# Store sizes, first additions and first row copies of a binarized 3x3 convolution

## The diff under test

The stores become 1, 1, then fifteen of 2 blocks, eight of 4, three of 8, then 2, 2, 2, 1, 1 (33 stores instead of 32). The additions of blocks 2 to 7 take one block each instead of two (blocks 0 and 1 were already single). VectorE copies the `rows` of pieces 1 and 2 (blocks 1, and 2 to 3) itself; GpSimd did. `LEADS` changes to match, with a lead of 3 from block 5 on. Four more matmuls of zeros stand behind the sum of load 5.

```
--- before.py
+++ after.py
@@ -20,20 +20,22 @@
 
 LOADS = (8,) + (16,) * 4 + (8, 4, 4, 4, 2, 1, 1)
 SIGNS = (1, 1) + (2,) * 7 + (4,) * 20
-STEPS = (1, 1) + (2,) * 46 + (1, 1)
-STORES = (1, 1) + (2,) * 19 + (8,) * 6 + (2, 2, 2, 1, 1)
+ADDS = (1,) * 8 + (2,) * 43 + (1, 1)
+STORES = (1, 1) + (2,) * 15 + (4,) * 8 + (8,) * 3 + (2, 2, 2, 1, 1)
 
 LATE = 3
 WHOLE = 2
 
 
+
+DVE_ROWS = 3
 POOL_ROWS = 16
 
 
-LEADS = (2,) * len(STEPS)
-
-
-WARM = {6: 5, 7: 4, 8: 4}
+LEADS = (1, 2, 0, 2) + (3,) * (len(ADDS) - 4)
+
+
+WARM = {5: 4, 6: 5, 7: 4, 8: 4}
 WARM_LAST = 9
 
 
@@ -61,7 +63,7 @@
     F32, BF16, FP8, I32 = mybir.dt.float32, mybir.dt.bfloat16, mybir.dt.float8e4, mybir.dt.int32
     ACT, ALU, AX = mybir.ActivationFunctionType, mybir.AluOpType, mybir.AxisListType
     loads, signs = spans(LOADS), spans(SIGNS)
-    steps = spans(STEPS)
+    adds, stores = spans(ADDS), spans(STORES)
     early = len(loads) - LATE
     with ExitStack() as stack:
         sbuf = lambda name, shape, dt: stack.enter_context(nc.sbuf_tensor(name, shape, dt))
@@ -142,9 +144,9 @@
 
         def rows_are_copied(i):
 
-            if i == 0:
-                return dve_rows, 1
-            return (pool_rows, i) if i < POOL_ROWS else (act_rows, i + 1 - POOL_ROWS)
+            if i < DVE_ROWS:
+                return dve_rows, i + 1
+            return (pool_rows, i + 1 - DVE_ROWS) if i < POOL_ROWS else (act_rows, i + 1 - POOL_ROWS)
 
         block = stack.enter_context(nc.Block())
 
@@ -155,8 +157,8 @@
                 columns = slice(GROUP_COLS + first * W if j else 0, GROUP_COLS + end * W)
                 sp.dma_start(matrix_and_image[:, columns], x[:, columns]).then_inc(loaded[j], 16)
             sp.dma_start(raw_weights[:], weights).then_inc(weights_in, 16)
-            for first, end in spans(STORES):
-                sp.wait_ge(added, next(g for g, (_, last) in enumerate(steps) if end <= last) + 1)
+            for first, end in stores:
+                sp.wait_ge(added, next(g for g, (_, last) in enumerate(adds) if end <= last) + 1)
                 sp.dma_start(out[:, first * W:end * W], image[:, first * W:end * W]).then_inc(stored, 16)
             sp.wait_ge(stored, 16 * len(STORES))
 
@@ -177,15 +179,14 @@
                                            ALU.is_gt, ALU.subtract).then_inc(weights_signed, 1)
 
             def copy_piece(i):
-                if i == 0:
-                    dve.wait_ge(signed, 1)
-                    nc.vector.tensor_copy(*rows(0)).then_inc(dve_rows, 1)
-                elif i == 1:
-
-                    dve.wait_ge(signed, 2)
+                if i < DVE_ROWS:
+                    dve.wait_ge(signed, i + 1)
+                    nc.vector.tensor_copy(*rows(i)).then_inc(dve_rows, 1)
+                if i == 1:
+
                     dve.wait_ge(dve_rows, 1)
                     nc.vector.tensor_copy(*below(1)).then_inc(below_copied, 1)
-                else:
+                elif i:
                     dve.wait_ge(*rows_are_copied(i - 1))
                     dve.wait_ge(*rows_are_copied(i))
                     if i == 2:
@@ -195,7 +196,7 @@
 
 
             piece = 0
-            for g, (first, end) in enumerate(steps):
+            for g, (first, end) in enumerate(adds):
                 while piece < len(signs) and signs[piece][0] <= end + LEADS[g]:
                     copy_piece(piece)
                     piece += 1
@@ -243,7 +244,7 @@
             pool.wait_ge(zeroed, 4)
             for i in range(len(signs)):
                 pool.wait_ge(signed, i + 1)
-                if 0 < i < POOL_ROWS:
+                if DVE_ROWS <= i < POOL_ROWS:
                     nc.gpsimd.tensor_copy(*rows(i)).then_inc(pool_rows, 1)
                 nc.gpsimd.tensor_copy(*above(i)).then_inc(pool_above, 1)
 
@@ -273,10 +274,10 @@
 
 
             pe.wait_ge(weights_signed, 1)
-            for g, (first, end) in enumerate(steps):
+            for first, end in adds:
                 if end > BANKS:
 
-                    pe.wait_ge(added, next(h for h, (_, last) in enumerate(steps) if end - BANKS <= last) + 1)
+                    pe.wait_ge(added, next(h for h, (_, last) in enumerate(adds) if end - BANKS <= last) + 1)
                 for k in range(first, end):
                     piece = next(i for i, (_, last) in enumerate(signs) if k < last)
                     if k == signs[piece][0]:
```

## The program it belongs to

```
x: (8, 32, 384, 384) float32      W: (32, 32, 3, 3) float32

g  = x split into 16 groups of 2 channels
n  = (g - mean(g)) / sqrt(var(g) + 1e-5)       # mean and variance over 2 x 384 x 384
out = x + conv2d(sign(n), sign(W), stride 1, padding 1)
```

## Baseline

| what | value |
|---|---|
| median of 3 runs | 129.31 us |
| profiled execution: own time, span | 129.73 us, 127.7 us (cores 125.0 to 127.7) |
| busy: PE, DVE, ACT, POOL | 60.1, 71.8, 61.8, 21.2 us |
| L204 additions | 50, 43.8 us |
| L194 `below` copies | 27, 9.6 us |
| first addition starts; last addition ends | 66.01 us; near 115.6 us |
| addition of blocks 30, 31 ends (chain) | 82.54 us |
| addition of blocks 38, 39 ends (chain) | 86.80 us |
| addition of blocks 46, 47 ends (chain) | 91.71 us |
| stores issued by SyncE | 32, from 66.57 us to 116.2 us |

### Profiler output for the unedited kernel

How to read it: one execution, slowest core, us unless ns; L and a number is a source line. 1 busy time by engine, 2 the same in 40 slices (tenths; PEclk the granted TensorE clock), 3 DMA queues, 4 the chain that set the end, 5 groups by cost and what they waited for, 6 DMA issues and landing times.

```text
span 127.7 us, 1624 instructions; the slowest of 8 cores (125.0 to 127.7 us)
## 1 busy us (share of the span) xinstructions
PE 60.1 (47%) x618; PEld 37.5 (29%) x618; DVE 71.8 (56%) x92; ACT 61.8 (48%) x67; POOL 21.2 (17%) x53
## 2 busy tenths in 40 slices
PE   0001000100100100168879999999999999990000
PEld 0001000100100100143437565656666666650000
DVE  0004007209109019543659999999999999992000
ACT  4004008008008017443699999999999980000000
POOL 3000000000000000000078677532133130000000
PEclk9999999999999999999999999999999999999555
DMA  3999999999999999999105999999599999999970
GB/s 88 325 293 285 316 331 354 323 331 339 331 339 346 323 327 302 360 331 293 57 3 191 356 380 344 329 348 349 206 404 367 354 331 344 358 331 359 328 241 20
DMA packets 6487, 38.11 MB, mean 298 GB/s; under 512 B 720, under 2 KB 1616, under 8 KB 4944
## 3 DMA queue, kind: packets, MB, share of 16 engines
q1 hardware_dynamic: 6480, 38.01, 87.7%
HBM read 19.14 MB, written 18.87 MB: 298 GB/s over the span
## 4 chain that ended last, share of the span: by engine, by line
DVE 36%; DMA 32%; SPq 16%; issue 3%; ACT 2%; PE 2%; DVEq 0%; POOL 0%
DMA matrix_and_image<-x_pieces 32%; DVE matrix_and_image L204 30%; SPq L156 16%; DVE win_b L194 5%; ACT win_b L230 2%; PE psum L296 1%; DVE sums L170 0%; DVEq L66 0%; PE psum L270 0%; POOL win_a L247 0%; ACT scaled_totals L220 0%; DVEq L193 0%
## 5 line engine op out<-in xcount | busy, mean ns | idle before, releaser
L296 PE MATMUL psum<-win_a,sign_weights 128*64 128x384 fp8e4 x288 | 48.8, 328 | 1.0 <-DVE win_b L194 0.8
L296 PE MATMUL psum<-win_b,sign_weights 128*64 128x384 fp8e4 x288 | 48.8, 328 | 0.0
L170 DVE TENSOR_REDUCE sums<-matrix_and_image 128x1 f32<-128x3072 f32 (+3 forms) x11 | 20.9, 1898 | 41.6 <-DMA matrix_and_image<-x_pieces 41.4
L204 DVE TENSOR_TENSOR matrix_and_image<-psum,matrix_and_image 128x768 f32<-128x768 f32 (+1 forms) x50 | 43.8, 909 | 0.2 <-PE psum L296 0.2
L230 ACT ACTIVATE win_b<-matrix_and_image,minus_mean 128x1536 fp8e4<-128x1536 f32 (+2 forms) x29 | 37.4, 1346 | 0.0
L215 ACT ACTIVATE psum<-matrix_and_image 128x3072 f32<-128x3072 f32 (+3 forms) x11 | 17.3, 1571 | 41.6 <-DMA matrix_and_image<-x_pieces 41.5
L296 PEld LDWEIGHTS psum<-win_a,sign_weights 128*64 128x64 bf16 x288 | 29.5, 109 | 19.0 <-DVE win_b L194 5.9
L266 PE MATMUL psum<-sums,matrix_and_image 128*128 128x2 f32 x18 | 4.8, 338 | 53.1 <-DVE sums L170 53.1
L296 PEld LDWEIGHTS psum<-win_b,sign_weights 128*64 128x64 bf16 x288 | 29.5, 109 | 0.0
L248 POOL COPY win_a<-win_b 32x384 int32<-32x384 int32 (+3 forms) x29 | 13.5, 464 | 79.3 <-ACT win_b L230 78.5
L266 PEld LDWEIGHTS psum<-sums,matrix_and_image 128*128 128x128 f32 x18 | 4.5, 301 | 54.4 <-DVE sums L170 43.0
(11 more groups left out here) (13 smaller groups left out, 2.6 us busy)
## 6 DMA issues: line engine op xcount, KB each, us to landing
matrix_and_image<-x_pieces SPq DMA_DIRECT2D x4, 3072.0 KB, 31.7
out_rows<-matrix_and_image SPq DMA_DIRECT2D x6, 1536.0 KB, 9.4
out_rows<-matrix_and_image SPq DMA_DIRECT2D x22, 384.0 KB, 4.2
matrix_and_image<-x_pieces SPq DMA_DIRECT2D x3, 768.0 KB, 51.9
matrix_and_image<-x_pieces SPq DMA_DIRECT2D x1, 1600.0 KB, 8.6
matrix_and_image<-x_pieces SPq DMA_DIRECT2D x1, 1536.0 KB, 48.6
out_rows<-matrix_and_image SPq DMA_DIRECT2D x4, 192.0 KB, 5.4
matrix_and_image<-x_pieces SPq DMA_DIRECT2D x1, 384.0 KB, 54.6
```

The lines of the kernel that those rows point to most:

```text
L170: nc.vector.tensor_reduce(total, part, AX.X, ALU.add).then_inc(dve_summed, 1)
L204: nc.vector.tensor_tensor(in_blocks[:, first:end], psum[:, bank:bank + end - first, 0:W], in_blocks[:, first:end], ALU.add).then_inc(added, 1)
L296: done = nc.tensor.matmul(psum[tile * TILE:(tile + 1) * TILE, k % BANKS, 0:W], sign_weights[:, at:at + TILE], window[:, start:start + W], ...
```

## On the chip

The kernel now needs 0.61% less time.

The changed kernel takes 128.76 us (median of 22 executions, 127.38 to 130.63) beside 129.28 us (22 executions) for the kernel before. The ratio is 0.9939, 95% interval [0.9913, 0.9964]: 0.3 to 0.9% faster, about 0.8 us.

What follows compares the result with a forecast made beforehand. Transfers, not VectorE, were taken to bind the kernel from 70 us on. The hole's 0.8 to 1.4 us, minus 0.2, plus 0.1 gave about 0.9 us off 129.3: 128.4 us, range 127.5 to 129.2.

Steps and rivals of the forecast that it cites:

- Transfers bind, VectorE does not: From 70 us on: transfers set the end, with DMA shares of 0.96 and 0.97 late in the span.
- The hole is worth 0.8 to 1.4 us: First eight-block store, waiting for block 47: 0.8 us lost on core 0, 1.4 us on core 2.
- Four-block stores are ready before the queue runs dry, and at most 0.2 us of the hole stays: Stores from block 32: four-block ones come in time; the first eight-block store, waiting for block 71, leaves at most 0.2 us.
- The head gives 0.1 us: First additions: 0.3 us sooner by VectorE's own copies, used up by block 7; counted as 0.1 us gained.
- The four warming matmuls touch nothing, as the granted clock is 1.00: Four added matmuls beside the loads: no effect, since the granted clock is already 1.00.
- The slower case, VectorE short up to block 16: VectorE's 0.8 us more work starves stores up to block 16, moving the hole forward: 129.8 us; slower given 0.04.

Runs made afterwards that it cites:

- a second series: The changed kernel itself, unaltered, run again beside the kernel before: ratio 0.9973 [0.9936, 1.0009].

## Afterwards

### Why the prediction was right, and where its steps were not

The forecast was 128.4 us with a range of 127.5 to 129.2; 128.76 us is inside, and about 0.9 us of gain was forecast where 0.8 was measured (ratio 0.994; a second series gave 0.997, with an interval of 0.994 to 1.001). **The main cause is the closed hole in the stores.** Before the change the DMA engines of a core stood idle for 1.66 us on the mean of the cores while the first eight-block store waited for its last block; after it that stretch has none. With the store sizes of the changed kernel put back to the old ones the ratio to the kernel before was 1.001 [0.997, 1.005]; with the store sizes changed alone it was 0.995 [0.992, 0.999], and the mean spans of the cores were 127.2 and 126.5 us against 127.4.

- *Transfers bind, VectorE does not.* Right. With sixteen-block stores the idle time grew by 3.0 us, and the mean span of the cores by 3.5 us, although VectorE's work was the same; 0.6 of the 3.5 us stands ahead of the hole, where the first additions of two cores came late. In the kernel before, each core moved a steady 344 to 353 GB/s between 100 and 110 us, all eight at work. This agrees with what the Trainium skill says in "HBM Reference", Specifications (TRN2): the two cores of a pair share their memory's bandwidth, about 358 GB/s for each when both stream.

- *The hole is worth 0.8 to 1.4 us.* Right. The 1.66 us of idle engines are partly made up, because the rate is 394 GB/s in the 4 us behind the hole and 369 in the next 4, against 354 later: 4 x 40 / 354 + 4 x 15 / 354 = 0.6 us comes back, and 1.0 us is left.

- *Four-block stores are ready before the queue runs dry, and at most 0.2 us of the hole stays.* The first half missed, the size held. The engines did run dry where the sizes now step up: 0.42 us idle on the mean of the cores in front of the first four-block stores and 0.17 us in front of the first eight-block store, together 0.6 us. But the rate behind them is 373 and 377 GB/s for 4 us each, which makes up 4 x 19 / 354 + 4 x 23 / 354 = 0.5 us and leaves a net 0.1. So 1.0 - 0.1 = 0.9 us, which is the 0.31 MB by which the changed kernel is ahead 50 us behind the last sum.

- *The head gives 0.1 us.* The mechanism was right: the first addition came 0.37 us sooner on the mean of the cores (0.3 forecast), and the one-block additions and VectorE's own copies used that up. The sum did not follow from its terms: 0.3 us forward less 0.4 and 0.4 us of work is -0.5 and not 0.1. The work was priced too high, for on core 0 it took back only the 0.27 us of the head start, later than forecast: 0.23 us was left at block 7 and 0.01 at block 15 (12.36 us behind the last sum against 12.37). That the term of 0.1 did no harm is luck. 4.41 MB had moved 18 us behind the last sum in both kernels, and with the old store sizes the new head took as long as the old one, within 0.5%.

- *The four warming matmuls touch nothing, as the granted clock is 1.00.* Drawn from one column, which cannot carry it. The granted clock said 1.00 on cores where nine matmuls of 512 columns took 444 ns each (1.15 columns per ns, the pace of the 1.2 GHz level) and on cores where they took 233 ns (2.2, that of 2.4 GHz). Only the durations show the level there. Such slow or partly slow sets (286 to 444 ns each) stand on 11 of 40 cores without the four and on 2 of 24 with them, and each delayed the first addition by 0.5 to 2.1 us. That the four are the reason is not shown, as 3 of 8 and 2 of 8 cores had one in profiles taken side by side, and neither is a worth in time: with and without the four the mean spans were 126.53 and 126.60 us. The Trainium skill says in "TensorE: Matmul & The Clock Gate", in Part 1, on the clock gate, that the array's clock is halved when idle and released by activity; the two durations agree with two such levels.

- *The slower case, VectorE short up to block 16.* It did happen in part: idle from 8 to 18 us behind the last sum went from 0.29 to 0.46 us. That is 0.17 us, which the earlier start paid for.

One thing stood in no step: the metric is the slowest core, and it gained less than the mean. Beside the kernel before on one chip, the changed kernel's mean span fell by 0.8 us (127.30 to 126.53) and its slowest core by 0.45 (128.42 to 127.97). The slowest core is 1.1 us above the mean before, 1.4 in the changed kernel and with the new store sizes alone, 1.2 with the old ones put back, and 1.9 with two-block stores only. The even cores are 0.8 us longer than the odd ones before, 1.3 us in the changed kernel and 2.2 us with two-block stores only, but 0.8 us with the new store sizes alone. So the cores come further apart in every kernel without the hole, and the reason stays open; that it is the sharing of memory within a pair is argued, not shown.

### What to carry to other kernels

When the queue that sets the end has one slice below full, look for the transfer that waits there for its last piece: a step in transfer size opens a hole as long as the time to produce the larger piece less what the queue still holds at that moment, and it must be worked out for every step of the list, the new small ones too. Count the bytes behind a hole before you price it: here 0.6 us of idle engines at the small steps cost 0.1 us. Smaller everywhere was not the answer: two-block stores had no hole and were 1.1% slower than a mix with one of 1.7 us, though late first additions on four cores may be a part of that. Follow a head start down the timeline: the 0.27 us of core 0 were gone by block 15, and no gain in time could be measured.

### What the runs showed of the hardware

- The granted-clock column can read 1.00 over matmuls at half pace. Of the 13 profiled cores whose nine warming matmuls took 286 to 444 ns each it showed the lower level on three, two of them in the changed kernel, and 1.00 throughout on ten. On core 3 of the kernel with sixteen-block stores it did show it:

```profile
64.00:66.00 2.00, 2.00 (x6) 0.74 (x7) 0.82 (x3) 1.76 (x5) 0.56 (x2) 0.50 0.01 4
```

  There nine warming matmuls took 390 ns each. On the core with 444 ns the column stayed at 1.00 throughout. Read the durations of equal matmuls beside it.
- Behind an idle stretch the stores run faster for some us (393 and 394 GB/s against 344 to 354 in steady flow), so a short hole costs less than its length: 1.66 us idle cost about 1.0. A longer hole won back no more than that: 3.0 us of additional idle time cost 2.9 us. Why the rate rises is not shown.
- Equal work on eight cores did not end at equal times here. Four of the eight spans in the second profile of the changed kernel:

```profile
core 0: 128.7 us, clock 0.963
core 1: 126.0 us, clock 0.975
core 2: 127.5 us, clock 0.960
core 3: 125.2 us, clock 0.978
```
